# A transformer layer with product-key experts on eight cores: order of the start, of the third cycle and of the tail

## What was changed

`WARM` and `WARM2` are products on zeros at the start. The powers of the first two chunks are both computed from the row in PSUM, and TensorE takes the first two chunks bank by bank. GpSimd waits for the small vectors before its first load, and the first chunk of u stands first in SyncE's queue. The first two down products are cut into their dense and expert halves. One eviction pair goes ahead of two silus on ScalarE, one sum behind a gate pass on VectorE. The last tile's final norm is split at column 448 and written as subtract and multiply.

```diff
--- before.py
+++ after.py
@@ -31,9 +31,10 @@
 LN_TOP = float(np.log(65000.0))
 
 PTOP = 1e34
-WARM = 9
-WARM2 = 3
+WARM = 6
+WARM2 = 1
 RAW = 3
+LASTC = 448
 U_PIECES = [(0, 3, 4), (0, 4, 6), (0, 6, 8), (0, 8, 12), (0, 12, 16), (1, 0, 8), (1, 8, 16)]
 
 
@@ -192,6 +193,9 @@
     def blk(c, n):
         return c * KC + n + 1
 
+    def pw_turn(j, h):
+        return {(1, 0): 2, (0, 1): 3}.get((j, h), 2 * j + h + 1)
+
     def adds_by(k):
         return k - (1 if k >= 4 else 0)
 
@@ -226,8 +230,7 @@
 
 
     def sync_all(sp):
-        sp.dma_start(ident_f, identm).then_inc(s_idf, 16)
-        for i in range(1, RAW):
+        for i in range(RAW):
             sp.dma_start(u_raw[i], u_pre[0][:, i * 512:(i + 1) * 512]).then_inc(s_raw[i], 16)
 
         sp.wait_ge(s_bu, 6)
@@ -286,7 +289,7 @@
         for i in range(NT - 6, NT - 1):
             store_out(sp, i, s_out_sp)
         sp.wait_ge(s_last, 1)
-        sp.dma_start(out_h[(NT - 1) * 128:NT * 128, 512:1024], acc[NT - 1][:, 512:1024]).then_inc(s_out_sp, 16)
+        sp.dma_start(out_h[(NT - 1) * 128:NT * 128, LASTC:D], acc[NT - 1][:, LASTC:D]).then_inc(s_out_sp, 16)
         sp.wait_ge(s_out_sp, 16 * 6)
 
     def store_x1t(sp, i):
@@ -343,6 +346,7 @@
             load_slice(g, wu, wupt, 0, j // PARTS, j % PARTS, s_wu)
 
     def pool_all(g):
+        g.wait_ge(s_vec, 16)
         for i in range(5):
             load_upre(g, i)
         load_bmt(g, 0)
@@ -494,7 +498,19 @@
 
 
     def pe_v(t):
-        for j in range(NT - 4):
+        for j in range(2):
+            t.wait_ge(s_ucast, j + 1)
+            t.wait_ge(s_pw, pw_turn(j, 0))
+            for b in range(4):
+                pe_v_part(t, 0, b, j)
+            t.wait_ge(s_pw, pw_turn(j, 1))
+            for b in range(4, 6):
+                pe_v_part(t, 0, b, j)
+        for b in range(6, 8):
+            t.wait_ge(s_lna, b - 5)
+            for j in range(2):
+                pe_v_part(t, 0, b, j)
+        for j in range(2, NT - 4):
             if j < RAW:
                 t.wait_ge(s_ucast, j + 1)
             else:
@@ -504,8 +520,6 @@
             for nh in range(2):
                 t.wait_ge(s_pw, 2 * j + nh + 1)
                 for b in range(4 * nh, 4 * nh + 4):
-                    if j == 0 and b >= 6:
-                        t.wait_ge(s_lna, b - 5)
                     pe_v_part(t, 0, b, j)
         t.wait_ge(s_upre[4], 16)
         t.wait_ge(s_pw, 2 * NT)
@@ -640,12 +654,15 @@
         m.then_inc(s_up, 1)
 
     def pe_out(t, n, k):
+        pe_out_dense(t, n, k)
+        pe_out_experts(t, n, k)
+
+    def pe_out_dense(t, n, k):
         tt, h = out_order(n)[k]
         idx = n * 8 + k
         bank = ps[4 + idx % 3]
         if n % NCH == 0:
             t.wait_ge(s_wd[h], 16 * PARTS * (n // NCH + 1))
-            t.wait_ge(s_we[h], 16 * PARTS * (n // NCH + 1))
         if idx == 0:
             t.wait_ge(s_gelu, 2 * NT)
             t.wait_ge(s_c1, 6 * NT)
@@ -656,6 +673,12 @@
                 t.wait_ge(s_h, n * 8 + ic + 1)
             t.matmul(bank[:], hs_block(n, ic)[:, tt * 128:(tt + 1) * 128],
                      half(wd, h)[:, ic * 512:(ic + 1) * 512], start=(ic == 0), stop=False)
+
+    def pe_out_experts(t, n, k):
+        tt, h = out_order(n)[k]
+        bank = ps[4 + (n * 8 + k) % 3]
+        if n % NCH == 0:
+            t.wait_ge(s_we[h], 16 * PARTS * (n // NCH + 1))
         t.wait_ge(s_sT[(4 * n + tt) % 6], 16 * ((4 * n + tt) // 6 + 1))
         for ec in range(KC):
             m = t.matmul(bank[:], sT[(4 * n + tt) % 6][:, ec * 128:(ec + 1) * 128],
@@ -740,8 +763,10 @@
         pe_up(t, 1, 1)
         pe_g(t, 1, 3)
         pe_up(t, 1, 2)
-        pe_out(t, 0, 0)
-        pe_out(t, 0, 1)
+        pe_out_dense(t, 0, 0)
+        pe_out_dense(t, 0, 1)
+        pe_out_experts(t, 0, 0)
+        pe_out_experts(t, 0, 1)
         pe_up(t, 1, 3)
         pe_g(t, 2, 0)
         pe_out(t, 0, 2)
@@ -839,9 +864,9 @@
     def act_pw(sc, j, h):
         if j == 0:
             sc.wait_ge(s_lrow, h + 1)
-        elif j == 1:
+        elif j == 2:
             sc.wait_ge(s_lna, h + 1)
-        row = ps[6 + h][:] if j == 0 else lna[:, h * 512:(h + 1) * 512]
+        row = ps[6 + h][:] if j < 2 else lna[:, h * 512:(h + 1) * 512]
         sc.activation(pw[j][:, h * 512:(h + 1) * 512], row, AF.Exp, scale=kcol_sb[:, j:j + 1]).then_inc(s_pexp, 1)
 
     def act_gelu(sc, i):
@@ -938,16 +963,21 @@
 
     def act_fin(sc, i):
         s = st2[i % 4]
+        if i == NT - 1:
+            a = acc[i][:, 0:LASTC]
+            sc.wait_ge(s_ln2, 16)
+            sc.wait_ge(s_root2, 4)
+            sc.activation(a, a, AF.Copy, scale=s[:, 6:7]).then_inc(s_fin, 1)
+            return
         if i < 12:
             sc.wait_ge(s_small2, 4 * (i + 1))
         else:
             sc.wait_ge(s_ln2, 4 * (i - 12 + 1))
-        a = acc[i] if i < NT - 1 else acc[i][:, 0:512]
-        sc.activation(a, a, AF.Identity, bias=s[:, 7:8], scale=s[:, 6:7]).then_inc(s_fin, 1)
+        sc.activation(acc[i], acc[i], AF.Identity, bias=s[:, 7:8], scale=s[:, 6:7]).then_inc(s_fin, 1)
 
     def scalar_all(sc):
         sc.dma_start(vecs_sb, vecs).then_inc(s_vec, 16)
-        sc.dma_start(u_raw[0], u_pre[0][:, 0:512]).then_inc(s_raw[0], 16)
+        sc.dma_start(ident_f, identm).then_inc(s_idf, 16)
         sc.wait_ge(s_ones, 1)
         sc.activation(spa[:, 0:1], ones, AF.Exp).then_inc(s_softplus, 1)
         sc.wait_ge(s_softplus, 1)
@@ -957,7 +987,10 @@
         sc.activation(spa[:], spa[:], AF.Ln, bias=1.0).then_inc(s_softplus, 1)
         sc.wait_ge(s_softplus, 3)
         sc.activation(lnc, spa[:], AF.Ln, bias=tiny).then_inc(s_softplus, 1)
-        for j in range(NT):
+        for h in range(2):
+            act_pw(sc, 0, h)
+            act_pw(sc, 1, h)
+        for j in range(2, NT):
             act_pw(sc, j, 0)
             act_pw(sc, j, 1)
         sc.wait_ge(s_apow, 1)
@@ -1061,9 +1094,9 @@
         act_h(sc, 2, 0)
         act_x1(sc, 6)
         act_x1(sc, 7)
+        act_gev(sc, 2, 3)
         act_silu(sc, 6)
         act_silu(sc, 7)
-        act_gev(sc, 2, 3)
         act_gev(sc, 3, 0)
         act_x1(sc, 8)
         act_silu(sc, 8)
@@ -1142,7 +1175,7 @@
         for tt in range(4):
             act_fin(sc, NT - 4 + tt)
         sc.wait_ge(s_fin, NT)
-        sc.dma_start(out_h[(NT - 1) * 128:NT * 128, 0:512], acc[NT - 1][:, 0:512]).then_inc(s_out_act, 16)
+        sc.dma_start(out_h[(NT - 1) * 128:NT * 128, 0:LASTC], acc[NT - 1][:, 0:LASTC]).then_inc(s_out_act, 16)
         sc.wait_ge(s_out_act, 16)
 
 
@@ -1193,12 +1226,12 @@
         a = pw[j][:, h * 512:(h + 1) * 512]
         if j == 0 and h == 0:
             v.wait_ge(s_vec, 16)
-        v.wait_ge(s_pexp, 2 * j + h + 1)
+        v.wait_ge(s_pexp, pw_turn(j, h))
         v.tensor_scalar(a, a, PTOP, sign_sb, ALU.min, ALU.mult).then_inc(s_pw, 1)
 
     def dve_lnrow(v, h):
         v.wait_ge(s_lrow, h + 1)
-        v.wait_ge(s_pexp, h + 1)
+        v.wait_ge(s_pexp, pw_turn(1, h))
         v.tensor_copy(lna[:, h * 512:(h + 1) * 512], ps[6 + h][:]).then_inc(s_lna, 1)
 
     def dve_ucast(v, j):
@@ -1388,15 +1421,15 @@
 
     def dve_last(v):
         s = st2[3]
+        a = acc[NT - 1]
         v.wait_ge(s_ln2, 13)
         v.bn_aggr(s[:, 12:14], bn2[1].rearrange("p (a b) -> p a b", a=2)).then_inc(s_ln2, 1)
         v.wait_ge(s_ln2, 14)
         v.tensor_scalar(s[:, 14:15], s[:, 13:14], EPS, None, ALU.add).then_inc(s_ln2, 1)
+        v.tensor_scalar(a[:, 0:LASTC], a[:, 0:LASTC], s[:, 12:13], None, ALU.subtract).then_inc(s_ln2, 1)
         v.wait_ge(s_root2, 4)
-        v.tensor_scalar(s[:, 7:8], s[:, 12:13], s[:, 6:7], -1.0, ALU.mult, ALU.mult).then_inc(s_ln2, 1)
-        v.wait_ge(s_ln2, 16)
-        v.tensor_scalar(acc[NT - 1][:, 512:1024], acc[NT - 1][:, 512:1024], s[:, 6:7], s[:, 7:8],
-                        ALU.mult, ALU.add).then_inc(s_last, 1)
+        v.tensor_scalar(a[:, LASTC:D], a[:, LASTC:D], s[:, 12:13], s[:, 6:7],
+                        ALU.subtract, ALU.mult).then_inc(s_last, 1)
 
     def vector_all(v):
         v.memset(tiny, 1e-30)
@@ -1404,12 +1437,12 @@
         v.memset(zeros, 0.0).then_inc(s_zero, 1)
         dve_ucast(v, 0)
         dve_pw(v, 0, 0)
+        dve_pw(v, 1, 0)
+        dve_ucast(v, 1)
+        dve_pw(v, 0, 1)
         dve_lnrow(v, 0)
-        dve_pw(v, 0, 1)
+        dve_pw(v, 1, 1)
         dve_lnrow(v, 1)
-        dve_ucast(v, 1)
-        dve_pw(v, 1, 0)
-        dve_pw(v, 1, 1)
         dve_ucast(v, 2)
         for j in range(2, NT):
             dve_pw(v, j, 0)
@@ -1492,8 +1525,8 @@
         dve_arg(v, 1, 1)
         dve_select(v, 1, 2)
         dve_first(v, 1, 2)
+        dve_second(v, 1, 2)
         dve_sum(v, 5)
-        dve_second(v, 1, 2)
         dve_arg(v, 1, 2)
         dve_select(v, 1, 3)
         dve_acc(v, 0, 7)
```

## The program it belongs to

```python
a = -softplus(A_diag)
bu = einsum('bld,nd->lbn', u, Bmat)
xs = scan(lambda x, b: a * x + b, h0, bu)          # state over time
y = einsum('lbn,on->blo', xs, Cmat) + einsum('bld,od->blo', u, Dmat)
x = layernorm(u + layernorm(gelu(y)) * gamma + beta)
q = x @ W_q.T                                      # 4 heads
sim = q . keys                                     # two sets of 64 keys per head
scores, pk = top_k(top_k(sim_x, 8) + top_k(sim_y, 8), 8)
w = silu((x . down_embed[indices]) * softmax(scores))
experts = sum(w * up_embed[indices])
dense = silu(x @ W_up.T) @ W_down.T
out = layernorm(x + dense + experts)
```

## Where the time went without the edit

| what | value |
|---|---|
| time, median of 3 runs | 1169.86 us |
| the profiled execution's own time | 1170.29 us |
| its span, slowest core (core 4) | 1168.7 us |
| spans of the other cores | 1164.9 to 1167.9 us |
| TensorE busy | 1153.9 us (99%) |
| VectorE busy | 988.6 us (85%) |
| ScalarE busy | 608.7 us (52%) |
| waits of TensorE, all kinds, in the list of its waits | 3.4, 2.1, 1.4, 0.3 and 0.2 us |
| DMA, mean over the span | 109 GB/s |

### Profiler output for the unedited kernel

The page is one execution under the profiler, slowest core; times in us unless marked ns, Lnnn a source line. Parts: engine busy times, 40 slices in busy tenths (PEclk is TensorE's granted clock), DMA queues, the critical chain, the costliest instruction groups (busy, mean ns, idle before and its releaser), DMA issues.

```text
span 1168.7 us, 16680 instructions; the slowest of 8 cores (1164.9 to 1168.7 us)
## 1 busy us (share of the span) xinstructions
PE 1153.9 (99%) x5476; PEld 525.9 (45%) x5476; DVE 988.6 (85%) x1072; ACT 608.7 (52%) x667; POOL 233.9 (20%) x343
## 2 busy tenths in 40 slices
PE   9999999999999899999999999999999999999997
PEld 4444444444444344444444444444444444444443
DVE  4556689989999999999999797887979797979775
ACT  7005577898855544454534352535353435758572
POOL 5003332275000001130000101100000130737350
PEclk9999999999999899999999999999999999999999
DMA  9999422289922128798223558913136796233123
GB/s 158 168 173 188 100 93 82 76 205 208 180 54 70 42 44 153 144 131 144 51 73 81 94 105 127 180 38 81 36 89 91 127 139 140 56 89 100 46 91 117
DMA packets 117011, 127.56 MB, mean 109 GB/s; under 512 B 72640, under 2 KB 73024, under 8 KB 115264
## 3 DMA queue, kind: packets, MB, share of 16 engines
q0 software_dynamic: 22752, 54.31, 28.8%
q1 hardware_dynamic: 93744, 71.65, 26.2%
q10 hardware_dynamic: 432, 0.55, 0.2%
HBM read 141.97 MB, written 16.78 MB: 136 GB/s over the span
## 4 chain that ended last, share of the span: by engine, by line
PE 88%; DVE 6%; DMA 3%; issue 3%; ACT 1%; DVEq 0%; POOL 0%; ACTq 0%; SPq 0%; POOLq 0%
PE ps L661 18%; PE ps L657 18%; PE ps L638 17%; PE ps L622 16%; PE ps L543 5%; PE ps L490 5%; PE ps L565 4%; PE ps L558 4%; DMA arena<-arena 1%; DMA x1t_h<-arena 1%; PE ps L606 1%; DVE arena L1255 1%; DMA arena<-u_pre 1%; DVE arena L1237 1%; DVE arena L1235 1%
## 5 line engine op out<-in xcount | busy, mean ns | idle before, releaser
L919 ACT ACTIVATE arena<-arena 128x4096 bf16<-128x4096 bf16 x64 | 231.3, 3614 | 229.5 <-DVE arena L1333 229.5
L661 PE MATMUL ps<-arena 128*128 128x512 bf16 x1024 | 241.9, 379 | 1.4 <-DMA arena<-arena 1.4
L657 PE MATMUL ps<-arena 128*128 128x512 bf16 x1024 | 241.9, 379 | 0.0
L622 PE MATMUL ps<-arena 128*128 128x512 bf16 x1024 | 230.7, 382 | 3.8 <-ACT arena L915 3.4
L638 PE MATMUL ps<-arena 128*128 128x512 bf16 x1024 | 226.2, 379 | 0.0
L622 PEld LDWEIGHTS ps<-arena 128*128 128x128 bf16 x1024 | 100.2, 98 | 129.1 <-issue 12.5
L661 PEld LDWEIGHTS ps<-arena 128*128 128x128 bf16 x1024 | 100.1, 98 | 122.5 <-issue 1.9
L657 PEld LDWEIGHTS ps<-arena 128*128 128x128 bf16 x1024 | 100.2, 98 | 120.8
L638 PEld LDWEIGHTS ps<-arena 128*128 128x128 bf16 x1024 | 100.2, 98 | 120.8
L1333 DVE TENSOR_TENSOR arena<-arena 128x4096 bf16<-128x4096 bf16 x64 | 146.4, 2287 | 2.9 <-DVE arena L1325 0.5
L1318 DVE TENSOR_TENSOR arena<-arena 128x4096 bf16<-128x4096 bf16 x64 | 146.3, 2286 | 2.4
(11 more groups left out here) (120 smaller groups left out, 933.1 us busy)
## 6 DMA issues: line engine op xcount, KB each, us to landing
arena<-x1t_h SPq DMA_DIRECT2D x16, 1024.0 KB, 6.5
arena<-xy_h SPq DMA_DIRECT2D x64, 256.0 KB, 3.0
arena<-det POOLq DMA_DIRECT2D x32, 256.0 KB, 6.1
arena<-u_tok SPq DMA_DIRECT2D x16, 512.0 KB, 4.1
arena<-wupt POOLq DMA_DIRECT2D x32, 256.0 KB, 8.6
arena<-wdnt POOLq DMA_DIRECT2D x32, 256.0 KB, 10.7
arena<-uem POOLq DMA_DIRECT2D x32, 256.0 KB, 14.8
out<-arena POOLq DMA_DIRECT2D x10, 512.0 KB, 3.0
```

Source lines behind the costliest of these rows:

```text
L622: m = t.matmul(ps[h][:], x1T[n % 2][:, tt * D + kc * 128: tt * D + (kc + 1) * 128], half(wg, h)[:, kc * 512:(kc + 1) * 512], start=(kc == ...
L657: t.matmul(bank[:], hs_block(n, ic)[:, tt * 128:(tt + 1) * 128], half(wd, h)[:, ic * 512:(ic + 1) * 512], start=(ic == 0), stop=False)
L661: m = t.matmul(bank[:], sT[(4 * n + tt) % 6][:, ec * 128:(ec + 1) * 128], half(we, h)[:, ec * 512:(ec + 1) * 512], start=False, stop=(ec = ...
L919: sc.activation(mw[q % 2], mw[q % 2], AF.Silu, scale=1.0 / XS).then_inc(s_silu, 1)
```

## Measured

New time over old: 0.9969, so close to no change.

The changed kernel took 1166.14 us (median of 6 runs, 1165.41 to 1167.23), the kernel before 1169.86 us (median of its first 3 runs; 1169.97 us over the four comparable ones of all 6). The ratio is 0.9969 with a 95% interval of 0.9958 to 0.9979: faster by 0.3%, and within 2%. The forecast was 1162.4 us, so the change brought about 3.7 us where 7.5 were promised. The time lies inside the predicted range of 1160.0 to 1166.5 us, at its slow end. Some executions of every kernel here have one die at a lower granted clock; its cores, and the time of such an execution, are left out of all medians and means.

A forecast was written before the change was run, and what follows sets the result against it. TensorE was taken to bound the kernel, busy 1153.9 of 1168.7 us. Gains of 5.9 + 1.4 + 0.6 + 0.4 = 8.3 us, less 0.8, gave 1162.4 us, range 1160.0 to 1166.5.

The forecast's parts named there:

- All 5.9 us should go: Third cycle: evicting before ScalarE's late silu removes TensorE's 3.02 us wait and 2.86 us of slow products behind it.
- The wait of 1.42 us for a transposed tile: Before the first down product with experts: a second dense group of 1.7 us covers TensorE's wait, counted as 1.4 us.
- The start was forecast 0.6 us shorter: At the start: 1.1 us expected gain, of which later GpSimd loads cost back about 0.5 us.
- The 1.1 us: At the start: gain expected from three fewer warm-up products and both first chunks taken in turn from PSUM.
- the weights of C: GpSimd's later loads: these weights land only some 1.5 us before use; about 0.5 us lost from the start's gain.
- the 1.7 us that I took: At the start: GpSimd's loads were taken to be 1.7 us later.
- The 0.8 us taken off for a meeting near 509 us: Near 509 us: VectorE has no idle time; a silu waits for it, holding evictions TensorE needs; 0.8 us deducted.
- The tail: At the end: one 0.21 us VectorE step and a gap go, about 0.4 us gained.

## Review

### Why the prediction was wrong

The kernel is bound by TensorE and the change can only move its few waits: that held. The measured gain of 3.7 us (1169.86 to 1166.14 us) comes mainly from one order on ScalarE: two evictions that free TensorE's banks now go ahead of two silus, the second of which waits for VectorE. With that as the only edit to the kernel before, the time went from 1169.67 to 1167.03 us. With that order alone taken back from the change, the mean span of the cores rose by 2.9 us, and the one execution that can be compared whole took 1168.68 us. The forecast of 7.5 us failed at its sum, in these steps:

- **"All 5.9 us should go": the mis-sized term.** It stood for TensorE's wait in the third cycle and the slow products behind it. Both did go on every core. But 3.02 + 2.86 us was the price on core 4 alone. All eight cores waited 3.02 us; the products behind it took 2.86 us too long on core 4, 1.5 to 1.7 us on four cores and nothing on three, 1.18 us on average. The mean price was 4.2 us. The slow products made core 4 the slowest core of that execution, so its price was the highest to be found, and I subtracted it from the time of all. On core 4 the granted clock read 0.50, the 1.2 GHz level, from 389 to 395 us. On core 1, where the 16 products took 5.30 us, it read 0.50 from 389 to 391 us and 1.00 from 392 us on. The Trainium skill, page "TensorE: Matmul & The Clock Gate", Part 1, has the gate at one of two ratios only. By that rule the 5.30 us rows are some products at one level and some at the other, and the 0.50 and 1.00 of core 1 agree.
- **The wait of 1.42 us for a transposed tile, counted as 1.4 us of gain: true of too few cores.** With the dense halves of the first two down products first, the wait is gone on all eight, here and in each of the five other kernels profiled with them. Before, two cores had 1.4 us of it, two 0.5 to 0.6, and four none: 0.5 us on average.
- **The start was forecast 0.6 us shorter and became longer.** This is the wrong sign in the sum. In the profiled executions it ended 1.05 us later on average and 2.9 us later on core 1, the slowest; over all runs, putting the four old parts back lowered the mean span of the cores by 0.5 us. The step I left out is the exchange of two loads: SyncE's queue now starts with 256 KB of u, and the 64 KB identity stands behind the small vectors in ScalarE's. I took the landing of the small loads to be no limit. The identity landed 3.7 to 5.4 us after its issue where it had been 1.9 to 2.6, and the vectors, whose place had not changed, in 3.2 to 4.6 where it had been 2.1 to 2.8. TensorE stood for 0.7 to 2.3 us, on three cores last for the identity and on five for `ln a`, which ScalarE makes from the vectors, and the 16 products behind that took up to 3.76 us. With only these two loads put back, the identity landed in 1.9 to 2.7 us and the mean span fell from 1163.1 to 1162.6 us, that of the whole old start. With nine and three warm-up products again it stayed at 1163.2 us, and without GpSimd's wait at 1163.2 us too. No run put back only one of the two loads. The Trainium skill, page "DMA: Bandwidth & Descriptors", section "Queues, rings and completion order", says that each DMA engine takes the queues it has work for in turn, a packet at a time. By it, small loads in one queue share the engines with large ones in the other; the later landing agrees, but no run here shows the turns themselves.
- **The gain promised by earlier products was not there to take.** The 1.1 us stood for fewer warm-up products (three ahead of the products that spread `ln a`; the change also leaves out two behind them) and the new order of the first chunks. With the old places of the two loads the spreading products started up to 1.1 us earlier than before (4.74 us, was 5.86), and TensorE then waited up to 1.4 us for powers and up to 1.4 us for u near 40 us. With nine warm-up products one core waited 2.2 us there. I had looked for a late load only at the weights of C, near 84 us, where no wait came. GpSimd's loads also went out later than the 1.7 us that I took: at 4.9 to 6.4 us instead of 1.6, since they wait for the late vectors. That cost nothing measurable, as the kernel without this wait shows (mean span 1163.2 us).
- **The 0.8 us taken off for a meeting near 509 us: right kind, wrong place.** The advanced TensorE met a silu at 414 us, not at 509, and lost 0.58 us. With the eviction order as the only edit it lost 1.2 us there, on cores with and without the wait for the tile. The other 0.6 us is probably what VectorE's sum behind the gate pass is worth: it is the only edit to VectorE's order in these cycles, and with it the silu near 385 us starts 0.6 us earlier against TensorE. No run moved the sum alone.
- **The tail** gave 0.24 us on average from the start of the last eight products to the end (8.89 to 8.65 us), where 0.4 was forecast.

The terms of the profiled cores add up. They are -3.02 us for the wait, -1.18 for the slow products, -0.49 for the tile, +0.58 at 414 us, -0.24 for the tail and +1.05 for the start, together -3.3 us, and the mean span went from 1166.4 to 1163.2 us. The slowest core stood 1.5 us above the mean in both kernels over the runs (1168.0 to 1166.5 before, 1164.6 to 1163.1 after). In the profiled executions the extreme of the slow products was taken away, and a wider spread of the start took its place: it ended at 257.1 to 258.4 us before and at 257.6 to 260.0 us after. That a start without spread would make the slowest core gain more is plausible but open: with the old start it stood 1.1 us above the mean in four runs, with only the two loads put back 1.4 us in six.

### What to carry to other kernels

Where the metric is the slowest of several cores, price each stall on every core before you subtract it: what made the trace's core the slowest is a worst case, and the next core stands close behind with another reason. An eviction that frees a bank should stand ahead of a long activation whose input is not ready; moved there, 4.2 us of stall became 0.6 to 1.2 us at the next such pair, so look for that pair too. At the start put the smallest loads that everything waits for first in their queue, with no large load issued first in the queue beside them.

### What the runs showed of the hardware

A wait of TensorE of one length is followed by different clocks on different cores. Behind 3.02 us, the next 16 products took between 3.61 and 6.48 us, and five of eight cores fell to the 1.2 GHz level (granted clock 0.50); behind 2.2 to 2.4 us at the same place two of eight did; behind 2.2 and 2.3 us near 40 us, on one core each of two kernels, the clock stayed at 1.00, and so it did behind 1.4 us. At the start, with six warm-up products and waits of only 0.7 to 0.9 us, four cores split: three had the 16 spreading products take 3.75 us and one 2.02 us. A landing is not a property of the load: over four kernels each, 64 KB took 1.9 to 2.9 us at the head of one queue and 3.4 to 5.5 us as second in another, with 768 KB in the first queue beside it. 21 KB, first in its queue in all eight, took 2.0 to 3.1 us in the first four and 3.0 to 4.6 us in the others.
